# A decoder block: padded rows for two DMA layouts, and other shares of ScalarE and VectorE in the first feed-forward block

**Profile.** One profiled execution on the slowest core, in us unless ns is written; L12 is line 12 of the kernel. 1 busy time (PEld: TensorE's weight loads), 2 busy tenths in 40 slices (PEclk: granted clock), 3 DMA queues, 4 the chain that ended last, 5 costly groups with the idle time before them and its releaser, 6 DMA issues. The chain is left out here.

```text
span 2588.1 us, 30844 instructions
## 1 busy us (share of the span) xinstructions
PE 1913.0 (74%) x8952; PEld 1097.9 (42%) x8952; DVE 1747.9 (68%) x4015; ACT 1061.1 (41%) x2993; POOL 656.2 (25%) x988
## 2 busy tenths in 40 slices
PE   4698989989956899995788597778750102788887
PEld 3243444444333566664333245644410001555554
DVE  1776757768523677776449697668752886988885
ACT  1265656656722555553256340111151522333332
POOL 4222132221100111111014203423320000555554
PEclk8799999999988999998899798989875555899998
DMA  5304133031015000001000000010010001000000
GB/s 136 89 31 93 33 71 78 15 95 41 2 70 157 1 1 0 0 0 37 0 0 0 0 0 1 9 61 6 1 28 21 1 1 31 7 11 13 11 11 17
DMA packets 55192, 76.16 MB, mean 29 GB/s; under 512 B 19600, under 2 KB 44545, under 8 KB 51457
## 3 DMA queue, kind: packets, MB, share of 16 engines
q1 hardware_dynamic: 52761, 74.24, 10.6%
q10 hardware_dynamic: 2304, 0.40, 0.1%
HBM read 48.22 MB, written 26.01 MB: 29 GB/s over the span
## 5 line engine op out<-in xcount | busy, mean ns | idle before, releaser
L513 DVE TENSOR_REDUCE nm<-banks 128x1 f32<-128x512 f32 (+3 forms) x608 | 369.6, 655 | 178.4 <-PE banks L706 153.1
L453 ACT ACTIVATE PT<-banks 128x512 f32<-128x512 f32 (+3 forms) x768 | 345.4, 493 | 237.4 <-PE banks L719 231.9
L1464 PE MATMUL banks<-XT,wguT 128*128 x576 | 256.8, 606 | 59.4 <-ACTq L1608 25.5
L702 PE MATMUL banks<-Ks,Qs 96*128 96x512 bf16 (+3 forms) x768 | 237.4, 340 | 64.9 <-DMA Ks<-parts_d 53.1
L719 PE MATMUL banks<-Qs,Ks 99*128 99x512 bf16 (+3 forms) x768 | 251.5, 334 | 15.0 <-ACT PT L453 10.1
L1464 PEld LDWEIGHTS banks<-XT,wguT 128*128 128x128 f32 x576 | 110.8, 194 | 205.0 <-issue 189.7
L1136 ACT ACTIVATE Pr<-banks,nmx 128x77 f32<-128x77 f32 x512 | 158.7, 329 | 90.2 <-DVE nmx L1010 87.3
L387 POOL TENSOR_SCALAR_AFFINE_SELECT PT<-PT 128x512 f32<-128x512 f32 x128 | 81.2, 635 | 420.8 <-ACT PT L453 420.8
L2384 PE MATMUL banks<-wguT,h_xqT 128*128 128x352 f32 x512 | 166.0, 479 | 0.4 <-ACT h_xqT L2465 0.3
L734 PE MATMUL banks<-PT,V 128*32 128x512 f32 (+3 forms) x1536 | 164.9, 501 | 0.0
L1185 PE MATMUL banks<-G,xnT 128*128 (+2 forms) x384 | 151.3, 518 | 0.9 <-ACT xnT L1145 0.9
(11 more groups left out here) (349 smaller groups left out, 3829.8 us busy)
## 6 DMA issues: line engine op xcount, KB each, us to landing
parts_d<-part SPq DMA_DIRECT2D x96, 128.0 KB
Qs<-parts_d SPq DMA_DIRECT2D x16, 384.0 KB
Ks<-parts_d SPq DMA_DIRECT2D x16, 384.0 KB
vw_d<-vws SPq DMA_DIRECT2D x32, 154.0 KB
VW<-vw_d SPq DMA_DIRECT2D x4, 1152.0 KB
X<-in_x_dram SPq DMA_DIRECT2D x4, 1024.0 KB
Qs<-parts_d SPq DMA_DIRECT2D x16, 256.0 KB
Ks<-parts_d SPq DMA_DIRECT2D x16, 256.0 KB
```

The source lines that it names most:

```text
L453: act.activation(PT[:, K % 3, h, 0:n], scores_at(G, k, h)[:, 0:n], ACT.Exp, scale=HD0 ** -0.5).then_inc(exp_done, 1)
L513: dve.tensor_reduce(out, a, AX.X, ALU.max, negate=True).then_inc(s_maxed, 1)
L702: mm = pe.matmul(o[:, a * stride:a * stride + k1 - k0], Qs[0:ROWS, G % NG, h, t * P:(t + 1) * P], Ks[0:ROWS, G % NG, h, k0:k1], start=True ...
L1464: mm = pe.matmul(ps[:, m, :], env.wguT[:, c, k, m * P:(m + 1) * P], env.XT[:, c, bass.ds(BLK * b, BLK)], start=c == 0, stop=c == CH - 1)
```

**Starting point.**

- time, median of 3 runs: 2587.32 us (2584.78 to 2589.2)
- the profiled execution's own time: 2589.81 us
- its span in the trace: 2588.1 us
- mean granted TensorE clock: 0.88
- busy: PE, DVE, ACT, POOL: 74%, 68%, 41%, 25%
- sigmoid pass: 1340 to 1453 us
- product pass: 1465 to 1560 us
- last distance ends, first step of the warping begins: 1930, 1988.5 us

**Computes.**

```python
# causal self-attention, 16 heads of 16
scores = jnp.einsum('bqhd,bkhd->bhqk', q, k) * d ** (-0.5)
attn = jax.nn.softmax(jnp.where(mask, -jnp.inf, scores), axis=-1)
...
# first feed-forward block; act_qdq rounds to 16 bits with one scale for the whole tensor
x = act_qdq(x)
up = act_qdq(x @ lpbq_dequant(w_up).T)
gate = act_qdq(x @ lpbq_dequant(w_gate).T)
sig = fixed_qdq_u16(jax.nn.sigmoid(gate))
gate = act_qdq(gate * sig)
o = act_qdq(gate * up)
return o @ lpbq_dequant(w_down).T
...
# alignment: distances of 77 context rows to 1024 tokens, cumulative cost, path back
D = jnp.sqrt(jnp.maximum(aa + bb - 2.0 * ab, 0.0))
R[i, j] = D[i, j] + min(R[i-1, j], R[i, j-1], R[i-1, j-1])
```

**Change tried.** It does four things. The rows of `parts_d` get 64 numbers of padding, so that a load of four heads' rows is no longer one run of 8 KB but four of 2 KB. The pieces of `costs` get two numbers of padding in SBUF (54 becomes 56 apart), so that the write of the blank and the reads move pieces of 216 bytes instead of rows of 20,952. In the sigmoid pass DVE clamps the sigmoid of the unit before (`limit`) right after the rounding of the next unit, and takes its product's maximum one unit later. In the product pass and in the tile pass, scaling moves from DVE to ACT; the product pass is unrolled, and its product is made in three pieces.

```diff
@@ -52,6 +52,9 @@
     yield sem
     nc.clear_and_free_semaphores(held)
     nc.all_engine_barrier()
+
+
+PAD = 64
 
 
 class Steps:
@@ -310,9 +313,9 @@
                     if b > 0:
                         sp.wait_ge(t_done, GH * NS * (NG * (b - 1) + g + 1))
                     for qk_no, place, kind, n, times in HM_RUNS + L_RUNS:
-                        src = parts_d[b:b + 1, g, qk_no, kind:kind + n].rearrange("o k d h n -> o (k d) (h n)")
+                        src = parts_d[b:b + 1, g, qk_no, kind:kind + n].rearrange("o k d h n -> o (k d) h n")
                         if times > 1:
-                            src = src.broadcast_to((times, n * HD0, GH * S))
+                            src = src.broadcast_to((times, n * HD0, GH, S))
                         sp.dma_start((Qs, Ks)[qk_no][HD0 * place:HD0 * (place + n * times), g, :, :], src).then_inc(stacked[g], 16)
 
                 store_parts(0, 0)
@@ -1527,24 +1530,29 @@
                     dve.wait_ge(prod, j + 1)
                     dve.tensor_reduce(most_s[:, bass.ds(j, 1)], unit_of(j), AX.XY, ALU.max, apply_absolute_value=True).then_inc(h_maxed, 1)
 
+                def limit(j, u):
+                    dve.wait_ge(sig_scaled, j + 1)
+                    dve.tensor_scalar(SG[:, u, :, :], SG[:, u, :, :], MAGIC, 65535.0, ALU.subtract, ALU.min).then_inc(sig_int, 1)
+
                 def step(j, u):
                     if in_loop(j) or j + 1 < 2 * NBLK:
                         to_int(j + 1)
+                    if in_loop(j) or j > 0:
+                        limit(j - 1, 1 - u)
                     b = j // 2
                     for i in range(M0 // 2):
                         m = M0 // 2 * u + i
                         dve.wait_ge(u_done, M0 // 2 * j + i + 1)
                         dve.tensor_reduce(most_u[:, bass.ds(b, 1), m], ps[:, m, :], AX.X, ALU.max, apply_absolute_value=True).then_inc(u_maxed, 1)
-
-                    dve.wait_ge(sig_scaled, j + 1)
-                    dve.tensor_scalar(SG[:, u, :, :], SG[:, u, :, :], MAGIC, 65535.0, ALU.subtract, ALU.min).then_inc(sig_int, 1)
-                    if in_loop(j) or j > 0:
-                        largest(j - 1)
+                    if in_loop(j) or j > 1:
+                        largest(j - 2)
 
 
                 dve.sem_inc(u_maxed, M0)
                 to_int(0)
                 units(dve, step)
+                limit(2 * NBLK - 1, 1)
+                largest(2 * NBLK - 2)
                 largest(2 * NBLK - 1)
 
             @block.scalar
@@ -1587,36 +1595,56 @@
 
         names = ("v_done", "v_int", "h_step", "h_int", "hu", "hu_maxed")
         v_done, v_int, h_step, h_int, hu, hu_maxed = (sem(n) for n in names)
+        PAIRS = M0 // 2
         with ExitStack() as inner, nc.Block() as block:
             U = inner.enter_context(nc.sbuf_tensor("U", [P, M0, BLK], F32))
+            block_of = lambda b: H[:, :, BLK * b:BLK * b + BLK]
 
             @block.vector
             def _(dve):
-                with dve.Fori(0, NBLK) as b:
-                    Hb = H[:, :, bass.ds(BLK * b, BLK)]
-                    dve.tensor_scalar(Hb, Hb, f_2, MAGIC, ALU.mult, ALU.add).then_inc(h_step, 1)
-                    dve.wait_ge(h_step, b + 1)
-                    dve.tensor_scalar(Hb, Hb, MAGIC, None, ALU.subtract).then_inc(h_int, 1)
+                def to_int(b):
+                    dve.wait_ge(h_step, PAIRS * (b + 1))
+                    dve.tensor_scalar(block_of(b), block_of(b), MAGIC, None, ALU.subtract).then_inc(h_int, 1)
+
+                to_int(0)
+                for b in range(NBLK):
                     dve.wait_ge(h_int, b + 1)
-                    dve.wait_ge(v_int, M0 * b + 2 * M0)
-                    dve.scalar_tensor_tensor(out=Hb, in0=U[:], scalar=-MAGIC, in1=Hb, op0=ALU.add, op1=ALU.mult).then_inc(hu, 1)
-                    dve.wait_ge(hu, b + 1)
-                    dve.tensor_reduce(most_h[:, bass.ds(b, 1), 0], Hb, AX.XY, ALU.max, apply_absolute_value=True).then_inc(hu_maxed, 1)
+                    for i in range(PAIRS):
+                        dve.wait_ge(v_int, M0 * b + 2 * i + 2)
+                        Hi = block_of(b)[:, 2 * i:2 * i + 2, :]
+                        dve.scalar_tensor_tensor(out=Hi, in0=U[:, 2 * i:2 * i + 2, :], scalar=-MAGIC, in1=Hi, op0=ALU.add, op1=ALU.mult).then_inc(hu, 1)
+                    if b + 1 < NBLK:
+                        to_int(b + 1)
+                    dve.wait_ge(hu, PAIRS * (b + 1))
+                    dve.tensor_reduce(most_h[:, b:b + 1, 0], block_of(b), AX.XY, ALU.max, apply_absolute_value=True).then_inc(hu_maxed, 1)
 
             @block.scalar
             def _(act):
-                act.sem_inc(v_int, M0)
-                with act.Fori(0, NBLK) as b:
+                def scale(b, i):
+                    Hi = block_of(b)[:, 2 * i:2 * i + 2, :]
+                    act.activation(Hi, Hi, ACT.Identity, scale=f_2, bias=magic[:]).then_inc(h_step, 1)
+
+                for i in range(PAIRS):
+                    scale(0, i)
+                for b in range(NBLK):
                     for m in range(M0):
                         act.wait_ge(v_done, M0 * b + m + 1)
-                        if m == 0:
-                            act.wait_ge(hu, b)
+                        if m % 2 == 0 and b > 0:
+                            act.wait_ge(hu, PAIRS * (b - 1) + m // 2 + 1)
                         act.activation(U[:, m, :], ps[:, m, :], ACT.Identity, scale=f_u, bias=magic[:]).then_inc(v_int, 1)
+                        if m % 2 == 1 and b + 1 < NBLK:
+                            scale(b + 1, m // 2)
 
             @block.tensor
             def _(pe):
-                with pe.Fori(0, NBLK) as b:
-                    project(pe, b, 1, v_done, (v_int,))
+                for b in range(NBLK):
+                    for m in range(M0):
+                        if b > 0:
+                            pe.wait_ge(v_int, M0 * (b - 1) + m + 1)
+                        for c in range(CH):
+                            mm = pe.matmul(ps[:, m, :], env.wguT[:, c, 1, m * P:(m + 1) * P], env.XT[:, c, BLK * b:BLK * b + BLK],
+                                           start=c == 0, stop=c == CH - 1)
+                        mm.then_inc(v_done, 1)
 
         stage_product(nc, env, "f0q_", unit_o, s_2, s_u, 1.0)
         stage_scale(nc, env, "f0o_", most_h[:, :, 0], unit_o, s_o, f_o)
@@ -1629,19 +1657,15 @@
             with nc.Block() as block:
                 @block.vector
                 def _(dve):
-                    def quantise(n, u):
-                        Hn = H[:, :, bass.ds(n * P, P)]
-                        if after_start(n, 2):
-                            dve.wait_ge(y_done, n - 1)
-                        dve.tensor_scalar(OQ[:, u, :, :], Hn, f_o, MAGIC, ALU.mult, ALU.add).then_inc(o_step, 1)
+                    def to_int(n, u):
                         dve.wait_ge(o_step, n + 1)
                         dve.tensor_scalar(OQ[:, u, :, :], OQ[:, u, :, :], MAGIC, None, ALU.subtract).then_inc(o_int, 1)
 
-                    quantise(0, 0)
+                    to_int(0, 0)
 
                     def step(n, u):
                         if before_end(n, 1):
-                            quantise(n + 1, 1 - u)
+                            to_int(n + 1, 1 - u)
                         if after_start(n, 1):
                             tail.finish(dve, n - 1, 1 - u, after_start(n, 3))
                         dve.wait_ge(y_done, n + 1)
@@ -1661,7 +1685,21 @@
 
                 @block.scalar
                 def _(act):
-                    tiles(act, lambda n, u: tail.keep(act, n, u))
+                    def scale(n, u):
+                        if after_start(n, 2):
+                            act.wait_ge(y_done, n - 1)
+                        act.activation(OQ[:, u, :, :], H[:, :, bass.ds(n * P, P)], ACT.Identity, scale=f_o, bias=magic[:]).then_inc(o_step, 1)
+
+                    scale(0, 0)
+
+                    def step(n, u):
+                        if before_end(n, 1):
+                            scale(n + 1, 1 - u)
+                        if after_start(n, 1):
+                            tail.keep(act, n - 1, 1 - u)
+
+                    tiles(act, step)
+                    tail.keep(act, NT - 1, 1)
                     act.wait_ge(tail.xkept, NT)
 
                 @block.tensor
@@ -1696,6 +1734,7 @@
 
 CHUNKS = 19
 W5 = -(-S // CHUNKS)
+WP = W5 + 2
 SLOTS = KV + CHUNKS
 assert SLOTS % 2 == 0
 GROUP = 32
@@ -1777,8 +1816,8 @@
             def _(sp):
                 sp.wait_ge(env.costs_set, 1)
                 for b in range(B):
-                    sp.dma_start(env.D_d[b:b + 1, 0:CHUNKS * (SLOTS + 1) * W5].rearrange("o (c x) -> (o c) x", c=CHUNKS),
-                                 env.costs[GROUP * b:GROUP * b + CHUNKS, :]).then_inc(env.costs_blank, 16)
+                    sp.dma_start(env.D_d[b:b + 1, 0:CHUNKS * (SLOTS + 1) * W5].rearrange("o (c s w) -> (o c) s w", c=CHUNKS, w=W5),
```

(15 more changed lines are left out.)

**Effect.** New time over old: 1.0087, so slower.

The changed kernel takes 2609.5 us (median of 4 runs, 2603.9 to 2613.9) against 2586.2 us: 1.0087 times the time before, 95% interval 1.0066 to 1.0109. It is 23 us slower. The profiled execution is the fastest of the four; its span is 2602.1 us, 14 us longer than the span before, which comes from an execution of 2589.8 us, slower than the median of its kernel.

The account below looks back on a forecast made before the run. No single engine was taken to bound the kernel; each stage has its own limit. 2587 - 31 (feed-forward) + 84 (distances), with nothing for score parts, gave 2640 us, 8 times in 10 between 2505 and 2670.

Parts of the forecast that it names:

- -31 + 84: Whole kernel: 31 us saved in the first feed-forward block, 84 us added by the loads in the distances.
- The mechanism in the distances: Loads of costs: 1,843 pieces of 216 B each, still one DMA engine, all four on the path, +84 us.
- the forecast's rival: Loads of costs: small pieces spread to eleven engines, about 6 us instead of 16, giving 2516 us; chance of faster 0.34.
- the price of a piece: Loads of costs: 20 ns per 216 B piece on one engine, 37 us a load, 21 us more than before.
- second figure: Distances: the path's pieces of 108 B, at 68 GB/s on 0.52 of the engines, took 13 ns each.
- The distances' term: After the last distance, DVE waits for four loads of costs, each 21 us longer: +84 us.
- The feed-forward sum: First feed-forward block: savings in the sigmoid and next passes, none counted in the tile pass, -31 us.
- 17 + 14 + 0: Sigmoid pass 17 us from faster roundings, next pass about 14 us from scaling moved to ACT, tile pass nothing.
- The score parts: Pieces from 8 KB to 2 KB: TensorE waits 53.1 us; a tenth either way is 5 us, none counted.

**Why the prediction was right on the side and wrong on the size.**

The forecast was 53 us slower (-31 + 84), 2640 us; the kernel became 23 us slower, 2609.5 us. The main cause of that outcome is the padding of `costs`: it made the stage of the distances 36.7 us longer (109.0 to 145.7 us). With that padding undone alone the kernel took 2566.4 us, 0.9921 of the time before. The side came out right because the loads of `costs` did slow down; the forecast's price for that was more than twice what it cost.

**The mechanism in the distances was right.** The forecast said that each load would become 1,843 pieces of 216 bytes, that its 19 rows would keep it on one DMA engine, and that all four loads lie on the path. The load ran at a share of 0.06 to 0.08 of the engines before and after, and when the same pieces were issued as 16 rows and 3 rows, the share rose to 0.60, a load took 8.8 us instead of 26.0, and the kernel 2538.6 us. So the forecast's rival, that small pieces alone would spread a load over more engines and make the kernel faster, fell. The Trainium skill, page "DMA: Bandwidth & Descriptors", section "Why a DMA increments its semaphore by 16 and not by 1", states the rule behind it: a DMA runs on the largest number of engines up to 16 that divides the slowest size of both access patterns. For 19 rows that is one and for 16 rows sixteen, and the trace agrees: a share of 0.06 is one of sixteen, and 0.60 is more than nine on average.

**The term that failed is the price of a piece.** The forecast took 20 ns for 216 bytes, from the rate and the engines' share of a write of such pieces, and so 37 us for a load, 21 us more than before. A load took 26.0 us from issue to use, 9.2 us more, and 4 x 9.2 = 37 us is the whole growth of the stage. The 20 ns were the length of one packet of that write (19.8 ns on average in the kernel before), and a packet's length is not its price where packets overlap: in the last load of the changed kernel they last 16.0 ns and follow each other every 13.1 ns, which makes 24 us for 1,843. With halves of 108 bytes a load took 36.7 us: 5 to 6 ns for each further piece, on top of bytes at the rate of the long rows. The forecast had a second figure, 13 ns from pieces of 108 bytes on many engines, which would have come out right, but by chance: on one engine such pieces follow each other every 9.5 ns. The distances' term should have been 37 us and not 84.

**The feed-forward sum was right by luck.** Forecast 17 + 14 + 0 = 31 us less, measured 21.3 + 5.3 + 4.4 = 31.0 us. In the sigmoid pass the forecast took 1.43 us as DVE's rounding without GpSimd beside it. That was a misread mean of four units, three of them at 0.96 us and one, beside a product, at 2.85 us. The rounding fell to 1.1 us, so the pass gave 21 us and not 17. In the product pass the forecast said that DVE alone sets the pace and counted 14 us; it gave 5, because TensorE was already busy 85.3 of 95 us there and now sets it (83.9 of 89). In the tile pass nothing was counted and 4 us came. With both paddings undone the kernel took 2551.3 us, 0.9854 of the time before or 38.6 us less, so the part is worth more than its three passes: 5 us more come in the retention behind them, which the forecast did not have.

**The score parts were counted as nothing, and cost 16 us.** The forecast looked only at TensorE's wait for these loads, and gave a shift of it no side. The wait stayed (53.1 and 51.4 us). But the small load of the rows' maxima, which ACT's queue issues and the scores wait for, landed later, up to 9.2 us after its issue instead of 6.8, and TensorE's wait for it rose from 4.7 to 14.3 us. With 8 KB runs put back alone, self-attention ended 15.5 us earlier and the wait was 4.3 us. This wait is 9.6 of the 17 us that self-attention grew by. TensorE's work is another 10.4: the same 4,256 matmuls took 642.1 instead of 631.7 us, since behind longer waits for the maxima the granted clock was lower (0.50 against 1.00 from 266 to 276 us, behind a wait of 2.6 us that the kernel before does not have). TensorE's other waits fell by about 3 us together. The number of pieces alone is not the reason: with as many 2 KB pieces but no padding and two DMAs a load, self-attention ended at 729.3 us, against 750.7 in the kernel before. With the padding kept and two DMAs a load it ended at 738.1. What in the single DMA of padded rows holds up the others is not settled.

The sum with the measured terms is -31 + 37 + 17 = +23 us. That it equals the difference of the medians is partly chance: the terms come from two executions only 14 us apart, where the retention gave another 5 us and the second feed-forward block 3.5 us, which is scatter. By the medians alone the parts are -39 us for the feed-forward part, +43 us for the padding of `costs` and +17 us for that of the score parts.

**What to carry to other kernels.**

Before the size of a DMA's pieces is changed, read from the share of the engines how many carry it: a load of 19 rows sits on one engine with long or short pieces, and another leading size (16 + 3) helped, here from 26.0 to 8.8 us. A packet's length is not its price where packets overlap; the time of a whole transfer of the same kind is. A transfer that nothing waits for longer can still delay a small one in flight beside it, so the waits to look at are those of all loads in flight; and a wait of TensorE can cost more than its length, here 10 us of slower matmuls beside 10 us of waiting. A mean over a few instructions may mix two kinds, so their single durations are worth reading before the mean is put into a sum.

**What was not expected of the hardware.**

- Loads of 128 to 384 KB with 8 KB runs lost to the same bytes in 2 KB runs issued as two DMAs of every other head: self-attention ended 21 us earlier (729.3 and 750.7 us), and TensorE's wait for the stacks fell from 53.1 to 34.9 us. A packet of 8 KB took 619 ns on average in the kernel before, and four of 2 KB at 107.5 ns, a mean with the stores in it, take 430. The lengths alone do not explain it: four at the changed kernel's 129.7 ns take 519, also less than 619, and its self-attention was 17 us longer.
- The same DMAs of score parts with rows 2,304 instead of 2,176 bytes apart ended self-attention 12 us earlier (755.8 and 767.9 us, one execution each), though their packets were nearly as long (126.7 and 129.7 ns).
- DVE's rounding of 1,536 numbers a partition takes 0.96 us alone and took 2.86 us where GpSimd multiplied beside it; an order in which the product runs beside the maxima instead brought it to 1.1 us. DVE's maximum of as many numbers is not slowed: 1.74 us beside a product (at 1358.1 us in the kernel before) and 1.75 us alone (at 1451.3 us).
